# A pairwise-interaction tower on 8 cores: 36 of 195 units in three passes of high and low parts, GpSimd's work in one sorted order

## What was changed

Units 31, 35, ..., 171 (36 units, 34 of them on one field each) are computed as high x high + high x low + low x high. The high parts are roundings to `float32r` by ScalarE; the low parts are differences by GpSimd. The same is done for the transposed fields that those units use (groups 14 to 24). ScalarE rounds unit u before the first of its own sums whose unit is at or behind u - 5; three split units are buffered. GpSimd's gathers and subtractions are sorted by one key, and the share of units that ScalarE sums goes from 62% to 57% (115 to 106 units). Each load has a semaphore of its own; their sizes stay.

```diff
-ACT_SHARE = 62
+ACT_SHARE = 57
+SPLIT_RANGE = (31, 172, 4)
+SPLITS = 3
+SPLIT_LEAD = 5
+LOW_LEAD = 4
+GATHER_LEAD = 16
+GATHERS_AFTER = (6, 2)
...
+def gathered_before(f):
+    return 0 if f == 0 else transposed_before(min(g for g in range(len(GROUPS)) if f in GROUPS[g])) - GATHER_LEAD
...
         @block.gpsimd
...
-            for f in range(FIELDS):
+            def gather(f):
                 c = gather_after(f)
                 if c is not None and (f == GATHERS_FIRST or c > gather_after(f - 1)):
-                    pool.wait_ge(k_loaded[c % RAW], k_loaded_value(c))
+                    pool.wait_ge(k_loaded[c], 16)
                 nc.gpsimd.indirect_dma_start(...)
+            def low_of_fields(g):
+                f, fields = field_slot(GROUPS[g][0]), len(GROUPS[g])
+                pool.wait_ge(x_high_ready, x_splits_through(g))
+                nc.gpsimd.tensor_tensor(xT_low[...], xT[...], xT_high[...], ALU.subtract).then_inc(x_low_ready, 1)
+            def low_of_unit(n):
+                pool.wait_ge(k_high_ready, n + 1)
+                nc.gpsimd.tensor_tensor(k_low[:, n % SPLITS, :], raw_cols(SPLIT_UNITS[n]),
+                                        k_high[:, n % SPLITS, :].bitcast(F32), ALU.subtract).then_inc(k_low_ready, 1)
+            work = sorted([(gathered_before(f), 0, f) for f in range(FIELDS)]
+                          + [(transposed_before(g) + 1, 1, g) for g in range(len(GROUPS)) if x_is_split(g)]
+                          + [(u - LOW_LEAD, 2, n) for n, u in enumerate(SPLIT_UNITS)])
+            for _, kind, n in work:
+                if kind == 0:
+                    gather(n)
+                elif kind == 1:
+                    low_of_fields(n)
+                else:
+                    low_of_unit(n)
...
         @block.scalar
...
                     nc.scalar.activation(xT[...], source, ACT.Copy).then_inc(x_ready, 1)
+                    if x_is_split(n):
+                        nc.scalar.activation(xT_high[...], source, ACT.Copy).then_inc(x_high_ready, 1)
...
+            def high_of_unit(n):
+                u = SPLIT_UNITS[n]
+                act.wait_ge(k_loaded[load_of(u)], 16)
+                if n >= SPLITS:
+                    act.wait_ge(dots_ready, SPLIT_UNITS[n - SPLITS] + 1)
+                nc.scalar.activation(k_high[:, n % SPLITS, :], raw_cols(u), ACT.Copy).then_inc(k_high_ready, 1)
...
+                    while rounded < len(SPLIT_UNITS) and SPLIT_UNITS[rounded] - SPLIT_LEAD <= u:
+                        high_of_unit(rounded)
+                        rounded += 1
                     sum_unit(u)
...
         @block.tensor
...
+                if u in SPLIT_UNITS:
+                    s = SPLIT_UNITS.index(u)
+                    pe.wait_ge(x_low_ready, x_splits_through(split_needs(u)))
+                    pe.wait_ge(k_low_ready, s + 1)
...
+                    if u in SPLIT_UNITS:
+                        high, low = k_high[:, s % SPLITS, start:stop], k_low[:, s % SPLITS, start:stop]
+                        nc.tensor.matmul(out, xT_high[:, field_slot(j), :], high, start=True, stop=False)
+                        nc.tensor.matmul(out, xT_high[:, field_slot(j), :], low, start=False, stop=False)
+                        last = nc.tensor.matmul(out, xT_low[:, field_slot(j), :], high, start=False, stop=True)
```

More of the change, by code:

```diff
@@ L21 @@
 F32 = mybir.dt.float32
+F32R = mybir.dt.float32r
 I32 = mybir.dt.int32
@@ L33 @@
 COLS = UNIT * EMBED
-CHUNK = 8
-CHUNK_COLS = CHUNK * COLS
 UNITS = PAIRS // UNIT
[L37 to L40, removed]
 BLOCKS = -(-IN1 // PART)
-RAW = 7
+LOAD_SIZES = [] + [8] * ((UNITS - sum([]) - 3) // 8) + [1] * 3
+RAW = 56
 IN_FLIGHT = 2
 RING = 6
+SPLIT_RANGE = (31, 172, 4)
[3 more added lines that the diff above has]
+GATHER_LEAD = 16
 MISC_BANK, H1_BANK, Y_BANK = 6, 7, 0
@@ L53 @@
 GATHERS_FIRST = 6
-GATHER_EARLY = 6
+GATHERS_AFTER = (6, 2)
 FIRST_FIELDS = 8
+SMALL_AT, W2_AT = 3, 20
 X_LEADS = {0: 1, 1: 3, 2: 4, 4: 6}
 Z_LAG = 10
-ACT_SHARE = 62
+BLOCK_LAG = 4
+ACT_SHARE = 57
 ACT_FROM = 7
@@ L103 @@
 ACT_SUMS = act_units()
+SPLIT_UNITS = list(range(*SPLIT_RANGE))
 def by_dve_through(u):
@@ L130, in field_slot, with load_of @@
     return f % FIELD_SLOTS
-def k_loaded_value(c):
-    return 16 * (c // RAW + 1)
+LOADS = [(sum(LOAD_SIZES[:l]), n) for l, n in enumerate(LOAD_SIZES)]
+def load_of(u):
+    return max(l for l, (first, _) in enumerate(LOADS) if first <= u)
 GROUPS = ([(1, 2)] + [(f,) for f in range(3, 20)] + [(f, f + 1) for f in range(20, 28, 2)]
@@ L148, in transposed_before, with fields_of, x_is_split, x_splits_through @@
     return max(first_use(g) - lead, transposed_before(g - 1) if g else 0, 0)
+def gathered_before(f):
+    return 0 if f == 0 else transposed_before(min(g for g in range(len(GROUPS)) if f in GROUPS[g])) - GATHER_LEAD
+def fields_of(units):
+    return {j for u in units for _, j in unit_pairs(u)}
+def x_is_split(g):
+    return bool(fields_of(SPLIT_UNITS) & set(GROUPS[g]))
+def x_splits_through(g):
+    return sum(x_is_split(v) for v in range(g + 1))
+def split_needs(u):
+    return max(g for g in range(len(GROUPS)) if fields_of([u]) & set(GROUPS[g]))
 def block_pairs_end(q):
@@ L172, in gather_after @@
         return None
-    return 0 if n < GATHER_EARLY else 1 + (n - GATHER_EARLY) // 2
+    l = 0
+    while n >= GATHERS_AFTER[min(l, len(GATHERS_AFTER) - 1)]:
+        n -= GATHERS_AFTER[min(l, len(GATHERS_AFTER) - 1)]
+        l += 1
+    return l
 def tower(nc, dense_ctx, ids, tables, kernels, W1, b1, W2, b2, W3, y):
@@ L186, in tower @@
         xT = sb("xT", [PART, FIELD_SLOTS, PART])
-        k_raw = sb("k_raw", [PART, RAW, CHUNK_COLS])
+        xT_high = sb("xT_high", [PART, FIELD_SLOTS, PART], F32R)
+        xT_low = sb("xT_low", [PART, FIELD_SLOTS, PART], F32R)
+        k_raw = sb("k_raw", [PART, RAW * COLS])
+        k_high = sb("k_high", [PART, SPLITS, COLS], F32R)
+        k_low = sb("k_low", [PART, SPLITS, COLS], F32R)
         h = sb("h", [PART, IN1])
@@ L205, in tower @@
         dense_loaded = sem("dense_loaded")
-        k_loaded = [sem(f"k_loaded{s}") for s in range(RAW)]
-        k_last_loaded = [sem(f"k_last_loaded{n}") for n in range(LAST_UNITS)]
+        k_loaded = [sem(f"k_loaded{l}") for l in range(len(LOADS))]
         w1_loaded = [sem(f"w1_loaded{q}") for q in range(BLOCKS)]
@@ L213, in tower @@
         x_ready = sem("x_ready")
+        x_high_ready = sem("x_high_ready")
+        x_low_ready = sem("x_low_ready")
+        k_high_ready = sem("k_high_ready")
+        k_low_ready = sem("k_low_ready")
         block_ready = sem("block_ready")
@@ L229, in bank_cols, with raw_cols @@
             return psum[:, b * COLS + start:b * COLS + stop]
+        def raw_cols(u, start=0, stop=COLS):
+            return k_raw[:, (u % RAW) * COLS + start:(u % RAW) * COLS + stop]
         block = ctx.enter_context(nc.Block())
@@ L239, in _ @@
             sp.dma_start(idx[:, :], ids).then_inc(ids_loaded, 16)
[L240 to L254, removed]
+            for l, (u, n) in enumerate(LOADS):
+                if u + n > RAW:
+                    sp.wait_ge(dots_ready, u + n - RAW)
+                if l >= IN_FLIGHT:
+                    sp.wait_ge(k_loaded[l - IN_FLIGHT], 16)
+                sp.dma_start(raw_cols(u, 0, n * COLS),
+                             kernels[:, u * COLS:(u + n) * COLS]).then_inc(k_loaded[l], 16)
+                if l == SMALL_AT:
                     sp.dma_start(bias1[:, :], b1).then_inc(bias_loaded, 16)
@@ L257, in _ @@
                     sp.dma_start(h[:, 0:DENSE], dense_ctx).then_inc(dense_loaded, 16)
-                if c % 3 == 2 and c // 3 < BLOCKS:
-                    load_w1(c // 3)
-                if c == LAST - 4:
+                if l >= SMALL_AT and (l - SMALL_AT) % 3 == 0 and (l - SMALL_AT) // 3 < BLOCKS:
+                    load_w1((l - SMALL_AT) // 3)
+                if l == W2_AT:
                     sp.dma_start(w2[:, :, :], W2.rearrange("(c p) n -> p c n", p=PART)).then_inc(w_loaded, 16)
@@ L282, in _ @@
                 ).then_inc(gathered[f], 16)
+            def low_of_fields(g):
+                f, fields = field_slot(GROUPS[g][0]), len(GROUPS[g])
+                pool.wait_ge(x_high_ready, x_splits_through(g))
+                nc.gpsimd.tensor_tensor(xT_low[:, f:f + fields, :].rearrange("p f b -> p (f b)"),
+                                        xT[:, f:f + fields, :].rearrange("p f b -> p (f b)"),
+                                        xT_high[:, f:f + fields, :].bitcast(F32).rearrange("p f b -> p (f b)"),
+                                        ALU.subtract).then_inc(x_low_ready, 1)
+            def low_of_unit(n):
[12 more added lines that the diff above has]
+                    low_of_unit(n)
         @block.scalar
@@ L290, in drain_misc @@
                     f, fields = field_slot(GROUPS[n][0]), len(GROUPS[n])
-                    nc.scalar.activation(xT[:, f:f + fields, :].rearrange("p f b -> p (f b)"),
```

(30 more changed lines are left out.)

## What the kernel has to compute

```python
e = stack([tbl_f[ids[:, f]] for f in range(40)], axis=1)      # 1024 x 40 x 128
row, col = all 780 pairs i < j
z = einsum('bnd,end,bne->bn', e[:, row], kernel, e[:, col])   # kernel: 128 x 780 x 128, 51 MB
h = concatenate([z, dense_ctx], axis=1)                       # 780 + 16
h = maximum(h @ W_top1 + b_top1, 0)
h = maximum(h @ W_top2 + b_top2, 0)
y = h @ W_top3
```

## The kernel as it stood

| what | before |
|---|---|
| time, median of 3 | 213.76 us (213.76 to 215.42) |
| the profiled execution | 214.85 us, span 212.8 us |
| PE busy | 189.1 us (89%) |
| DVE busy | 162.4 us (76%) |
| ACT busy | 143.8 us (68%) |
| POOL busy | 38.7 us (18%) |
| DMA | 56.13 MB; about 99% of the queues' time from 35 to 175 us, then nearly idle |
| PE by window, share busy | 0-35 us 44%, 35-60 us 96%, 60-190 us 100%, 190-205 us 95% |
| DVE by window, share busy | 60-100 us 83%, 100-140 us 90%, 140-175 us 90% |

### Profiler output for the unedited kernel

The page is one execution under the profiler, slowest core; times in us unless marked ns, Lnnn a source line. Parts: engine busy times, 40 slices in busy tenths (PEclk is TensorE's granted clock), DMA queues, the critical chain, the costliest instruction groups (busy, mean ns, idle before and its releaser), DMA issues.

```text
span 212.8 us, 3081 instructions; the slowest of 8 cores (210.3 to 212.8 us)
## 1 busy us (share of the span) xinstructions
PE 189.1 (89%) x570; PEld 95.1 (45%) x570; DVE 162.4 (76%) x762; ACT 143.8 (68%) x953; POOL 38.7 (18%) x47
## 2 busy tenths in 40 slices
PE   0014899999999999999999999999999999999976
PEld 0003354545355444554454544544544545444554
DVE  0000887989766999979989979899799998899951
ACT  2001126896965788698887968859788789788810
POOL 5736330331133203321332000000000000000000
PEclk9999999999999999999999999999999999999997
DMA  5999999999999999999999999999999992000000
GB/s 96 300 290 329 305 342 300 338 318 341 330 333 330 318 332 338 308 321 335 351 298 308 334 330 331 337 323 323 326 335 317 333 312 80 0 2 0 2 0 3
DMA packets 7201, 56.13 MB, mean 264 GB/s; under 512 B 1776, under 2 KB 2289, under 8 KB 4110
## 3 DMA queue, kind: packets, MB, share of 16 engines
q1 hardware_dynamic: 5902, 53.31, 75.6%
q0 software_dynamic: 1280, 2.62, 4.7%
HBM read 55.93 MB, written 0.00 MB: 263 GB/s over the span
## 4 chain that ended last, share of the span: by engine, by line
PE 80%; DMA 10%; ACT 3%; issue 2%; DVE 2%; POOL 1%; SPq 0%; DVEq 0%
PE psum L420 72%; DMA k_raw<-kernels 6%; DMA x<-tbl,idx 5%; PE psum L399 3%; ACT psum L305 3%; PE psum L377 2%; PE psum L447 2%; DVE psum L331 1%; POOL x L279 1%; PE psum L384 1%; PE psum L391 1%; ACT xT L291 0%; PE psum L454 0%; DVE psum L324 0%; SPq L239 0%
## 5 line engine op out<-in xcount | busy, mean ns | idle before, releaser
L420 PE MATMUL psum<-k_raw,xT 128*128 128x512 f32 (+3 forms) x440 | 173.8, 548 | 0.0
L305 ACT ACTIVATE psum<-psum 128x128 f32<-128x128 f32 x460 | 120.5, 262 | 33.9 <-DVE psum L324 30.4
L420 PEld LDWEIGHTS psum<-k_raw,xT 128*128 128x128 f32 x440 | 78.8, 193 | 77.7 <-issue 70.0
L331 DVE SCALAR_TENSOR_TENSOR psum<-psum,x 128x128 f32<-128x128 f32 x320 | 83.0, 325 | 35.5 <-issue 21.8
L324 DVE TENSOR_TENSOR psum<-psum,x 128x512 f32<-128x512 f32 x115 | 81.7, 715 | 8.0 <-PE psum L420 6.7
L305 ACT ACTIVATION_READ_ACCUMULATOR psum<-psum 128x1 f32 x460 | 85.7, 186 | 0.0
L279 POOL DMA_INDIRECT x<-tbl,idx x40 | 37.9, 947 | 78.0 <-DMA k_raw<-kernels 69.4
L331 DVE DVE_READ_ACCUMULATOR psum<-psum,x 128x1 f32 x320 | 45.3, 142 | 0.0
L377 PE MATMUL psum<-ident,x 128*128 128x128 f32 x39 | 9.6, 301 | 20.0 <-DMA x<-tbl,idx 18.9
L291 ACT ACTIVATE xT<-psum 128x128 f32<-128x128 f32 (+2 forms) x25 | 8.1, 324 | 24.2 <-PE psum L377 20.7
L377 PEld LDWEIGHTS psum<-ident,x 128*128 128x128 f32 x39 | 5.5, 146 | 30.0 <-issue 24.1
(11 more groups left out here) (11 smaller groups left out, 3.5 us busy)
## 6 DMA issues: line engine op xcount, KB each, us to landing
k_raw<-kernels SPq DMA_DIRECT2D x24, 2048.0 KB, 14.2
w<-W SPq DMA_DIRECT2D x6, 256.0 KB, 14.3
k_raw<-kernels SPq DMA_DIRECT2D x3, 256.0 KB, 7.1
x<-tbl,idx POOLq DMA_INDIRECT x40, 8.6
w<-W SPq DMA_DIRECT2D x1, 512.0 KB, 11.6
w<-W SPq DMA_DIRECT2D x1, 56.0 KB
idx<-ids SPq DMA_DIRECT2D x1, 20.0 KB, 1.9
bias<-b SPq DMA_DIRECT2D x1, 2.0 KB
```

Of the source, the lines that this page charges most:

```text
L305: last = nc.scalar.activation(products, products, ACT.Copy, accum_out=h[:, DENSE + p:DENSE + p + 1])
L331: last = nc.vector.scalar_tensor_tensor(dots, dots, 1.0, x[:, i, :], ALU.mult, ALU.mult, accum_out=h[:, DENSE + p:DENSE + p + 1])
L420: last = nc.tensor.matmul(bank_cols(bank(u), n * EMBED, (n + pairs) * EMBED), xT[:, field_slot(j), :], k_raw[:, c % RAW, cols], start=True ...
```

## Timing with the edit

New time over old: 1.073, so slower.

| what | before | after |
|---|---|---|
| ratio of the times | 1 | 1.073 (95% interval 1.068 to 1.077) |
| time | 213.8 to 215.4 us | 230.2 to 231.2 us |
| span of the profiled execution, slowest core | 212.8 us | 229.4 us |
| start of unit 16, median of 8 cores | 37.3 us | 47.5 us |
| from unit 16 to unit 51 | 34.7 us | 35.4 us |

The kernel became 7% slower; 213.2 us was forecast. The unit times are read from the first matmul record of each unit on every core. They put the loss in two places: 10.2 us before unit 16 and 4.6 us between units 51 and 171. In some executions, far more often in kernels with split units (9 of 12 of the changed kernel), some cores run at a lower granted clock, 0.85 to 0.92 on average, and take some per cent longer, for a reason that no run here settles; every time, span and unit time in this text is of executions, or of cores, that are free of it.

What follows compares the result with a forecast made beforehand. TensorE was taken to bound the kernel from 20 us to the end of the pair units. 213.8 - 8.3 + 5.2 + 3 = 213.7 us, put at 213.2 us for overlapping stalls; range 208.5 to 217.5 us.

Steps and rivals of the forecast that it cites:

- TensorE bounds the kernel, and three passes save 0.23 us a unit, 8.3 us in all: On TensorE, 36 split units take three passes, about 0.67 us, instead of 0.90 us each, removing 8.3 us.
- the 0.90 us of the prediction: On TensorE, a whole fp32 unit of two matmul records costs 0.90 us, from nine records in 4.03 us.
- Field 0 is issued thirteenth, lands 8.6 us later, VectorE starts at 31.5 us, and 5.2 us are lost for good: At the start, field 0's gather is issued at 22.75 us; unit 6 starts 4.6 us late, perhaps 0.6 us more.
- ScalarE, for which the prediction had 0.6 us: At the late start, perhaps 0.6 us more is lost while ScalarE follows.
- That nothing is won back: Behind the start, VectorE is 80 to 90% busy, so the late start's loss is not won back.
- The lead of 5 units is 4.5 us, about 3 us of stalls: In the split stretch, units wait for ScalarE's rounding and GpSimd's subtraction despite the 4.5 us lead: 3 us of stalls.
- The two durations: In the split stretch, ScalarE's rounding takes at most four times 262 ns, GpSimd's subtraction four times 0.28 us, 1.1 us.
- The bursts of gathers: In GpSimd's queue, three bursts of four gathers at 1.25 us stand ahead of a subtraction.
- Some stalls overlap the late start: Some split-unit stalls coincide with the late start, so the forecast is 213.2 us instead of the sum of 213.7.

## Review

### Why the prediction was wrong

It forecast 213.2 us (208.5 to 217.5), little or no change, and the kernel took 7% more, 230.2 us. **The main cause is that field 0, which VectorE needs for its first product, is gathered thirteenth; it alone makes the kernel before 4.1% slower** (224.0 to 226.6 us with only that moved, against 215.6 us), and unit 16 of the 195 starts 9.8 us later. The second is the lead of five units, too short for rounding and subtraction: 7.6 us of waits. Step by step:

- *TensorE bounds the kernel, and three passes save 0.23 us a unit, 8.3 us in all.* The mechanism was right, the size off. Where nothing waits, four units of which one is split take 3.27 us, against 3.43 us: 0.16 us a split unit, 36 x 0.16 = 5.8 us. A pass on the rounded type costs 0.23 us, so three cost 0.70 us; and the fp32 unit costs 0.86 us from start to start, not 0.90; the 0.90 us of the prediction was nine records' time with the tail of the last one in it. The Trainium skill, page "TensorE: Matmul & The Clock Gate", section "Wait — 56ns, not 53.3ns?", gives 215.7 ns from start to start for 512 columns at 2.4 GHz; four of them are the 0.86 us of this trace.
- *Field 0 is issued thirteenth, lands 8.6 us later, VectorE starts at 31.5 us, and 5.2 us are lost for good.* The mechanism was right, and the step that failed is this term's size: 10.2 us were lost at unit 16 (47.5 us against 37.3). Two parts were too small and one was missing. The gather took 9.7 to 12.0 us from its issue to VectorE's start, on the eight cores; 8.6 us was the median of all 40 gathers. TensorE stood for 7.2 us on the slowest core, and its clock was granted at 0.50 after that, so that six records took 3.73 us in place of 1.89: the sum had no term for it. And ScalarE, for which the prediction had 0.6 us, had its first product only at 41.96 us, after VectorE had worked off seven units by itself; the copy of the next transposed field stood behind those sums, so TensorE waited once more, 2.4 us (0.6 us at this place before). That nothing is won back was right: from unit 16 to unit 27 the changed kernel takes 10.0 us against 9.8.
- *The lead of 5 units is 4.5 us, about 3 us of stalls.* Also mis-sized. Between units 51 and 171 the changed kernel took 113.7 us, and 113.7 us with field 0 first too; with the rounding 9 units ahead in place of 5, the subtraction 8 in place of 4 and field 0 first, 106.1 us: 7.6 us of stalls there. The two durations had been sized well (0.62 us for the rounding and 1.27 us for the subtraction, against at most 1.05 and about 1.1 us); the lead itself was not. The lead is counted in ScalarE's own program, which runs behind TensorE, so the rounding of unit u mostly began while TensorE was at unit u - 3 or u - 4, not u - 5 (28 of the 36 on the slowest core), and it takes 0.62 + 1.27 us and the hand-overs from there. The bursts of gathers were where the prediction put them: unit 79's subtraction stood 2.3 us behind one.
- *Some stalls overlap the late start*, which was to take 0.5 us off the sum. The late start did hide a wait, but a far larger one that the prediction had not seen. With field 0 gathered first the changed kernel still took 227.2 us: the early start uncovered 7 us between units 27 and 35, because two gathers that wait for the sixth load stood ahead of unit 31's subtractions in GpSimd's queue: a hole of about 5 us on TensorE and half the clock behind it. With those two gathers moved behind the subtractions, the 14.2 us of that stretch became 8.0.

What the changed kernel lost against the kernel before, by the medians: 10.2 us at unit 16, 0.2 + 0.1 + 0.4 us to unit 51, 4.6 us to unit 171 (7.6 us of stalls less 3.0 us of saving) and 0.2 us behind it, 15.7 us in all; the last unit starts 16.0 us later (217.0 us against 201.0). The 3.0 us are less than the 0.16 x 30 = 4.8 us of the 30 split units in that stretch; with the longer lead TensorE comes earlier and waits for the gather of a field (units 87 to 91 take 4.5 to 5.2 us on the eight cores, 3.87 us before and 3.38 us with the short lead), which no run took away. With field 0 first, the longer lead and those two gathers moved the kernel took 212.2 us in one execution, 1.6% less than the 215.7 us of the kernel before on the same chip.

### What to carry to other kernels

When the work of an engine that takes its instructions in order is sorted by a key, print the order and look at the first item that each engine needs, and at every item that waits for a load: whatever is behind it waits as well, and removing one wait can uncover the next. Count a lead on the clock of the engine that needs the data, from the moment at which the producing engine comes to that point of its own program, not in program units. For a term such as a gather's landing, take the value of the stretch in question, not the median of the run, and add what an idle TensorE costs in clock afterwards (about 2 us here).

### What the runs showed of the hardware

- At a granted clock of 1.0, a 128 x 512 pass on the rounded type is issued 0.23 us after the one before, three for a unit, against 0.43 us for each of the two records of an fp32 unit.
- GpSimd's subtraction of 128 x 512 takes 1.27 us, of 128 x 128 0.46 us; ScalarE's rounding of 128 x 512 from SBUF takes 0.62 us. VectorE's fp32 product of 128 x 512 takes 0.718 us beside GpSimd's subtractions, 0.715 us before.
- A gather's issue occupies GpSimd for 0.94 us, and the next begins 1.25 us after it. Issued at about 22 us, while the loads fill the queues (DMA share 0.92 to 1.04), the gather of field 0 took 9.7 to 12.0 us to VectorE's start in the changed kernel, and 7.9 to 11.4 us in the kernel before with that gather thirteenth.
- Holes of 7.2, 8.5 and 5.0 us on TensorE, in three kernels, were each followed by a granted clock of 0.50 for some microseconds of work: in the first two six records took 3.73 and 3.78 us in place of 1.89, after the third six longer ones 5.03 us in place of 2.74. So such a wait cost about 2 us more than itself in these kernels.
